# Stage A of a four-stage kernel: the inverse alternates PSUM banks by level, the scan takes keys already multiplied by the inverse, and all engine orders are new

**Profile.** How to read it: one execution, slowest core, us unless ns; L and a number is a source line. 1 busy time by engine, 2 the same in 40 slices (tenths; PEclk the granted TensorE clock), 3 DMA queues, 4 the chain that set the end, 5 groups by cost and what they waited for, 6 DMA issues and landing times.

```text
span 1141.8 us, 18111 instructions
## 1 busy us (share of the span) xinstructions
PE 985.0 (86%) x6479; PEld 740.2 (65%) x6511; DVE 766.2 (67%) x1732; ACT 534.2 (47%) x1394; POOL 684.2 (60%) x822
## 2 busy tenths in 40 slices
PE   2586788878889898989998999999999989989896
PEld 1475576777656766667666767586767675665653
DVE  2221675594988688876978588868895995691351
ACT  2104323514556544743574455745674329318244
POOL 9203773996569745973698459846894697301200
PEclk9799899999999999999999999999999999999998
DMA  4000000000400050005000500060005000500500
GB/s 81 22 1 10 1 1 10 1 1 22 72 1 2 24 79 1 1 10 94 1 1 11 89 5 1 1 102 1 2 1 93 1 2 1 93 1 1 93 1 10
DMA packets 32329, 26.90 MB, mean 24 GB/s; under 512 B 5040, under 2 KB 30192, under 8 KB 32240
## 3 DMA queue, kind: packets, MB, share of 16 engines
q1 hardware_dynamic: 32240, 25.75, 12.9%
HBM read 17.35 MB, written 8.39 MB: 23 GB/s over the span
## 4 chain that ended last, share of the span: by engine, by line
PE 57%; DVE 19%; POOL 10%; ACT 8%; issue 6%; DVEq 0%; another core or an unknown queue 0%; ACTq 0%; POOLq 0%
PE psA L1332 24%; PE psD L1332 14%; PE psC L1332 11%; PE psB L1332 6%; DVE neg_max L1292 5%; DVE acc L1219 2%; DVE space_a L1053 2%; ACT space_d L739 2%; POOL prod L643 1%; POOL space_c L441 1%; DVE bn L1037 1%; POOL space_c L443 1%; ACT space_c L739 1%; DVE attn_tok L1161 1%; PE psB L1337 1%
## 5 line engine op out<-in xcount | busy, mean ns | idle before, releaser
L1332 PE MATMUL psA<-ident 128*128 128x128 f32 x1222 | 192.7, 279 | 0.3 <-issue 0.3
L1332 PEld LDWEIGHTS psA<-ident 128*128 128x128 f32 x1222 | 176.1, 194 | 17.8 <-issue 5.4
L739 ACT ACTIVATE space_d<-psD 128x512 f32<-128x512 f32 x264 | 145.6, 597 | 66.1 <-PE psD L1332 42.0
L654 POOL TENSOR_TENSOR prod<-score,qkv 128x512 f32<-128x512 f32 x128 | 163.2, 1307 | 4.7 <-ACT score L739 4.7
L643 POOL TENSOR_TENSOR prod<-qkv 128x512 f32<-128x512 f32 x128 | 161.4, 1288 | 7.4 <-DVE qkv L1132 6.7
L1292 DVE TENSOR_REDUCE neg_max<-psD 128x1 f32<-128x512 f32 x256 | 157.7, 679 | 11.4 <-PE psD L1332 11.1
L590 POOL TENSOR_TENSOR var_eps<-mv,eps_ln 128x4 f32<-128x4 f32 x32 | 6.5, 202 | 195.7 <-DVE mv L1042 195.7
L1332 PE MATMUL psA<-space_a 128*128 128x128 f32 x576 | 81.7, 291 | 27.7 <-DVE space_a L1053 25.9
L1332 PEld LDWEIGHTS psA<-space_a 128*128 128x128 f32 x576 | 74.4, 201 | 39.0 <-DVE space_a L1053 17.3
L1332 PE MATMUL psC<-space_c 128*128 128x128 f32 x608 | 88.3, 283 | 12.4 <-POOL decay L445 8.0
L1332 PEld LDWEIGHTS psC<-space_c 128*128 128x128 f32 x608 | 77.7, 193 | 28.1 <-POOL decay L445 15.7
(11 more groups left out here) (270 smaller groups left out, 2107.6 us busy)
## 6 DMA issues: line engine op xcount, KB each, us to landing
parts<-qk_part SPq DMA_DIRECT2D x16, 384.0 KB, 2.3
q_stack<-parts SPq DMA_DIRECT2D x48, 128.0 KB, 4.3
k_stack<-parts SPq DMA_DIRECT2D x48, 128.0 KB, 7.4
x_in<-in_L_attn_x SPq DMA_DIRECT2D x8, 256.0 KB, 5.6
out<-y SPq DMA_DIRECT2D x8, 256.0 KB, 2.3
...
```

The costliest lines, as they stand in the source:

```text
L654: gp.tensor_tensor(prod_pv(j)[:, some], p[:, some], v[:, some], ALU.mult).then_inc(pv_done.sem, 1)
L739: return nc.scalar.activation(out, in_, func, **more)
L1332: return pe.matmul(out, lhsT, rhs, start=start, stop=stop)
```

**Timings so far.**

| | us |
|---|---|
| median of 3 runs | 1147.66 (1147.56 to 1151.72) |
| the profiled execution: its time | 1143.51 |
| its span | 1141.8 |
| busy in the span: PE / PEld | 985.0 (86%) / 740.2 (65%) |
| busy: DVE / ACT / POOL | 766.2 (67%) / 534.2 (47%) / 684.2 (60%) |
| chain that ended last, by engine | PE 57%, DVE 19%, POOL 10%, ACT 8%, issue 6% |
| 611 idle matmuls of 128x128 (most of 1222 records of psA<-ident) | 192.7 busy |

**Task.**

```python
def _delta_scan(q, k, v, beta):
    def step(S, inp):
        q_t, k_t, v_t, b_t = inp
        Sk = jnp.einsum('bij,bj->bi', S, k_t)
        S = S + b_t[:, None, None] * (v_t - Sk)[:, :, None] * k_t[:, None, :]
        o_t = jnp.einsum('bij,bj->bi', S, q_t)
        return (S, o_t)
...
h = _rmsnorm(x, norm1_w)
q = h @ Wq
k = h @ Wk
k = k / jnp.maximum(jnp.linalg.norm(k, axis=-1, keepdims=True), 1e-12)
v = h @ Wv
v = _ema_scan(v, jax.nn.sigmoid(alpha_logit))
beta = jax.nn.sigmoid(h @ beta_w + beta_b)[..., 0]
attn_out = _delta_scan(q, k, v, beta)
x = x + attn_out @ Wo
h2 = _rmsnorm(x, norm2_w)
mlp = jax.nn.silu(h2 @ w_gate) * (h2 @ w_up) @ w_down
return x + mlp
...
x = _layernorm(x + _L0_attn_ref(x, ...))
x = _layernorm(x + _L0_ffn_ref(x, ...))
x = _layernorm(x + _L1_attn_ref(x, ...))
x = _layernorm(x + _L1_ffn_ref(x, ...))
```

**Patch.**

- Levels of the inverse: the product p of level l goes to bank l % 2 of stage A's two instead of always to bank 1. The product for `inv` goes to the other bank and that for `invT` to the same one as p. PE waits only for `inv` before p of the next level, and for `invT` after it; VectorE's two copies become steps of their own.
- The scan: v is turned to token rows in one transpose of four blocks during the last level, and ScalarE scales it by -beta into `v_neg`. The keys times the inverse are formed for chunks 1 to 3 by three products and one copy of ScalarE (`kbiT`). A chunk is then the product invT*v_neg plus kbiT*state, accumulated, and ScalarE's copy to `delta`; VectorE's step `resid` is gone. In each batch stage A has 17 products or transposes of 128x128 in the scan instead of 14.
- The banks behind the scan change places.
- The orders of all engines are written anew. `PE_ORDER` holds 905 F instead of 611; behind the last A of the last batch it holds 463 instead of 280.

```diff
--- before
+++ after
@@ -47,56 +47,59 @@
 PE_ORDER = (
-    "AFFAAASASAAAAAAFFAAFFAAFFAAFFAAFFAAFFAFAFAFFAFAFAFFAFAFAFFAFAFFAFFFFFFFFFFFFAFFAAAFFFFFFFFFFFFFFFFFF"
...
+    "AFFAAASASAAAAAAAAFFFAAAFFFAAAFFFAAAFFFAAAAAAAFFAFAFFAFAFAFFFFAFFFFFFFFFFFFFFFFFFFFAFFFFAAAFFFFFFFFFF"
...
@@ -261,10 +264,11 @@
         knT, kbT, qT, nLT, inv, invT, v_alpha, vT = (space_a[:, i, :] for i in range(8))
         knT, kbT, qT, nLT, inv, invT = (a.rearrange("p (c n) -> p c n", c=NT) for a in (knT, kbT, qT, nLT, inv, invT))
         outT = v_alpha.rearrange("p (c n) -> p c n", c=NT)
+        kbiT = kbT
         gate_th, hidT = space_a[:, 0:2, :], space_a[:, 2:4, :]
         kb = tile4("kb")
         join_p = tile4("join_p")
-        resid = tile4("resid")
+        v_neg = tile4("v_neg")
         k_ms = sb("k_ms", [P, NT])
         beta_th = sb("beta_th", [P, NT])
         neg_beta = sb("neg_beta", [P, NT])
@@ -363,7 +367,8 @@
         inv_done, invT_done = sig("inv_done", LEVELS - 1), sig("invT_done", LEVELS)
         p_ps, p_done = sig("p_ps", LEVELS - 1), sig("p_done", LEVELS - 1)
         inv_ps, invT_ps = sig("inv_ps", LEVELS - 2), sig("invT_ps", LEVELS - 1)
-        resid_ps, resid_done = sig("resid_ps", NT), sig("resid_done", NT)
+        vtok_ps, kbiT_ps = steps("scan_ps", 2)
+        v_scaled, kbiT_done = steps("scan_done", 2)
         delta_ps, delta_done = sig("delta_ps", NT), sig("delta_done", NT)
         state_ps, state_done = sig("state_ps", NT - 1), sig("state_done", NT - 1)
         outT_ps, aw_ps, down_ps = steps("out_ps", 3)
@@ -447,6 +452,10 @@
         def decays_on_pool(b):
             return b < B - 1
 
+        def level_bank(l):
+
+            return l % 2
+
         def prod_qk(j):
             return prod[:, j % 2, :].rearrange("p (h g d) -> p h g d", g=NH1, d=HD1)
 
@@ -809,15 +818,24 @@
                 yield
                 for l in range(1, LEVELS):
                     act.wait_ge(p_ps.sem, p_ps.at(b, l))
-                    fire(half_columns(join_p[:, :, :], l, 0), half_columns(bank4(psA, 1), l, 0), ACT.Copy
+                    fire(half_columns(join_p[:, :, :], l, 0), half_columns(bank4(psA, level_bank(l)), l, 0), ACT.Copy
                          ).then_inc(p_done.sem, 1)
                     yield
+                act.wait_ge(vtok_ps.sem, vtok_ps.at(b))
+                for c in range(NT):
+                    last = fire(v_neg[:, c, :], bank4(psA, 1)[:, c, :], ACT.Copy, scale=neg_beta[:, c:c + 1])
+                last.then_inc(v_scaled.sem, 1)
+                yield
                 for c in range(NT):
                     act.wait_ge(delta_ps.sem, delta_ps.at(b, c + 1))
-                    fire(delta[:, c, :], psA[:, 1, 0:P], ACT.Copy).then_inc(delta_done.sem, 1)
-                    yield
+                    fire(delta[:, c, :], psA[:, 0, 0:P], ACT.Copy).then_inc(delta_done.sem, 1)
+                    yield
+                    if c == 0:
+                        act.wait_ge(kbiT_ps.sem, kbiT_ps.at(b))
+                        fire(kbiT[:, 1:NT, :], bank4(psA, 1)[:, 1:NT, :], ACT.Copy).then_inc(kbiT_done.sem, 1)
+                        yield
                 act.wait_ge(outT_ps.sem, outT_ps.at(b))
-                fire(outT, bank4(psA, 0), ACT.Copy, scale=-1.0).then_inc(outT_done.sem, 1)
+                fire(outT, bank4(psA, 1), ACT.Copy, scale=-1.0).then_inc(outT_done.sem, 1)
                 yield
                 act.wait_ge(ms_done[1].sem, ms_done[1].at(b))
                 act.wait_ge(x1_done.sem, x1_done.at(b))
@@ -1089,27 +1107,23 @@
                     if l < LEVELS - 1:
                         dve.wait_ge(inv_ps.sem, inv_ps.at(b, l))
                         hold()
-                        take_half(inv, join, l, 0, bank4(psA, 0)).then_inc(inv_done.sem, 1)
+                        take_half(inv, join, l, 0, bank4(psA, 1 - level_bank(l))).then_inc(inv_done.sem, 1)
+                        yield
                     dve.wait_ge(invT_ps.sem, invT_ps.at(b, l))
                     hold()
-                    take_half(invT, joinT, l, 1, bank4(psA, 1)).then_inc(invT_done.sem, 1)
-                    yield
-                for c in range(NT):
-                    dve.wait_ge(resid_ps.sem, resid_ps.at(b, c + 1))
-                    ve.tensor_scalar(resid[:, c, :], psA[:, 0, 0:P], neg_beta[:, c:c + 1], None, ALU.mult
-                                     ).then_inc(resid_done.sem, 1)
-                    yield
-                    if c < NT - 1:
-                        dve.wait_ge(state_ps.sem, state_ps.at(b, c + 1))
-                        if c == 0:
-                            ve.tensor_copy(state[:, 1, :], psA[:, 1, P:2 * P]).then_inc(state_done.sem, 1)
-                        else:
-                            dve.wait_ge(state_done.sem, state_done.at(b, c))
-                            ve.tensor_tensor(state[:, c + 1, :], psA[:, 1, P:2 * P], state[:, c, :], ALU.add
-                                             ).then_inc(state_done.sem, 1)
-                        yield
+                    take_half(invT, joinT, l, 1, bank4(psA, level_bank(l))).then_inc(invT_done.sem, 1)
+                    yield
+                for c in range(NT - 1):
+                    dve.wait_ge(state_ps.sem, state_ps.at(b, c + 1))
+                    if c == 0:
+                        ve.tensor_copy(state[:, 1, :], psA[:, 0, P:2 * P]).then_inc(state_done.sem, 1)
+                    else:
+                        dve.wait_ge(state_done.sem, state_done.at(b, c))
+                        ve.tensor_tensor(state[:, c + 1, :], psA[:, 1, P:2 * P], state[:, c, :], ALU.add
+                                         ).then_inc(state_done.sem, 1)
+                    yield
                 dve.wait_ge(aw_ps.sem, aw_ps.at(b))
-                ve.tensor_tensor(x1[:, :, :], bank4(psA, 1), x_in[:, :, :], ALU.add).then_inc(x1_done.sem, 1)
+                ve.tensor_tensor(x1[:, :, :], bank4(psA, 0), x_in[:, :, :], ALU.add).then_inc(x1_done.sem, 1)
                 yield
 
                 for a in range(2):
@@ -1404,12 +1418,17 @@
 
 
                 for l in range(1, LEVELS):
+                    here, other = level_bank(l), 1 - level_bank(l)
                     pe.wait_ge(inv_done.sem, inv_done.at(b, l))
+                    for c in range(NT):
+                        last = mm(bank4(psA, here)[:, c, :], nLT[:, c, :], inv[:, c, :])
+                    last.then_inc(p_ps.sem, 1)
+                    yield
                     pe.wait_ge(invT_done.sem, invT_done.at(b, l))
-                    for c in range(NT):
-                        last = mm(bank4(psA, 1)[:, c, :], nLT[:, c, :], inv[:, c, :])
-                    last.then_inc(p_ps.sem, 1)
-                    free_bank[0] = 0 if l > 1 else None
+                    if l == LEVELS - 1:
+                        pe.wait_ge(vT_done.sem, vT_done.at(b))
+                        turn(bank4(psA, other), vT.rearrange("p (c n) -> p c n", c=NT)).then_inc(vtok_ps.sem, 1)
+                    free_bank[0] = other if 1 < l < LEVELS - 1 else None
                     yield
                     free_bank[0] = None
                     pe.wait_ge(p_done.sem, p_done.at(b, l))
@@ -1417,48 +1436,47 @@
                         pe.wait_ge(at_done.sem, at_done.at(b))
                     if l < LEVELS - 1:
                         for c in range(NT):
-                            last = mm(bank4(psA, 0)[:, c, :], invT[:, c, :], join_p[:, c, :])
+                            last = mm(bank4(psA, other)[:, c, :], invT[:, c, :], join_p[:, c, :])
                         last.then_inc(inv_ps.sem, 1)
                     for c in range(NT):
-                        last = mm(bank4(psA, 1)[:, c, :], join_p[:, c, :], invT[:, c, :])
+                        last = mm(bank4(psA, here)[:, c, :], join_p[:, c, :], invT[:, c, :])
                     last.then_inc(invT_ps.sem, 1)
                     yield
-                pe.wait_ge(vT_done.sem, vT_done.at(b))
                 pe.wait_ge(invT_done.sem, invT_done.at(b))
-                for c in range(NT):
-
-                    if c:
-                        pe.wait_ge(resid_done.sem, resid_done.at(b, c))
-                    mm_v = mm(psA[:, 0, 0:P], tile_of(vT, c), ident[:, :], stop=(c == 0))
-                    if c:
-                        pe.wait_ge(state_done.sem, state_done.at(b, c))
-                        mm_v = mm(psA[:, 0, 0:P], knT[:, c, :], state[:, c, :], start=False)
-                    mm_v.then_inc(resid_ps.sem, 1)
+                pe.wait_ge(v_scaled.sem, v_scaled.at(b))
+                mm(psA[:, 0, 0:P], invT[:, 0, :], v_neg[:, 0, :]).then_inc(delta_ps.sem, 1)
+                for c in range(1, NT):
+                    last = mm(bank4(psA, 1)[:, c, :], kb[:, c, :], invT[:, c, :])
+                last.then_inc(kbiT_ps.sem, 1)
+                yield
+                for c in range(NT - 1):
+                    pe.wait_ge(delta_done.sem, delta_done.at(b, c + 1))
```

(99 more changed lines are left out.)

**Forecast.** Stage A's waits bound the first batch; then PE, busy 106 of about 115 us per batch. Gains of 7, 5 and 18 us, less 4 for added products and 4 for interleaving, gave 1126 us, 1106 to 1150 in 8 of 10 cases.

**Effect.** Faster: a run takes 1.4% less time than it did.

| | us |
|---|---|
| before, median of 15 executions | 1147.66 (1141.51 to 1155.13) |
| after, median of 15 executions | 1141.23 (1123.82 to 1150.08) |
| ratio after / before | 0.9861, 95% interval 0.9821 to 0.9900 |
| the same comparison repeated with the experiments below | 0.9919, 0.9887 to 0.9951 (median 1135.94 against 1146.44) |

The first ratio is that of the six fastest of the 15 executions after, as the other nine lie over 1.5% above the fastest one; over all 15 the ratio of the means is 0.9922 (1139.5 against 1148.5 us), as in the repeat. So the kernel is about 0.8% faster, and 1.4% by its fastest executions alone.

A forecast was written before the change was run, and what follows sets the result against it.

The forecast's parts named there:

- The wait before each level's product: Stage A's inverse: PE's 0.72 us wait for the copy of invT goes, five times per batch, 3.6 us.
- The scan's turn through resid: Stage A's scan: 0.93 of a chunk's 2.66 us, VectorE's resid, goes four times, 3.7 us, less 0.3 allowed for keys product and copy.
- The second batch, 5 us: Stage A's second batch, with only B beside it, gains 5 us of the 7 us shorter chain.
- The other six, 3 us each: The remaining six batches gain about 3 us each, 18 us, since PE has some 9 us idle in 115.
- The three added products of each batch, 4 us on the path: Three added PE products of about 0.22 us per batch, 5 us in all, 4 counted on the path.
- The cost of the new interleaving, 4 us: The new interleaving of the orders with its added idle matmuls gives back 4 us.
- The strongest other side: 294 more idle matmuls, 65 us of PE, ahead of needed products; half costing gives 32 us, about 1158 us; slower 0.14.

**Why the prediction was right, and where its sum was not.**

**The main cause.** PE no longer waits for VectorE's copy of invT before each level's product p in stage A's inverse. With this one wait put back into the finished kernel, the time rose from 1135.9 to 1148.6 us, level with the kernel before (ratio 1.001, 0.998 to 1.004; by the ratios to the kernel before that ran beside each, the wait costs about 10 of these 13 us), and PE's waiting ahead of these products over the whole span from 7 to 14 us back to 27, where the kernel before has 26. With only this wait taken out of the kernel before, and the banks alternated for it, in its old orders, the time fell from 1146.4 to 1139.9 us (ratio 0.994, 0.992 to 0.996), most of the 0.8% (0.992, 0.989 to 0.995) that the whole change gained in the same series. What the shorter scan and the new orders add is less sure. The new orders carry the gain further in the early batches: with the new code in the old orders stage A's scan of the second batch was over 7 us earlier than before, with the whole change 13 to 17 us. At the end it shows clearly only with idle matmuls taken out: the whole change with 611 of them, as many as before, measured 0.985 (0.980 to 0.990, four executions). The new code in the old orders gave 0.2% (1142.7 us), but with 81 fewer idle matmuls and a granted clock of 0.956 against 0.970, so it does not show what the chain is worth there.

The forecast of 1126 us with a range of 1106 to 1150, faster at 0.74, had the direction and the mechanism right and the size too large: of the 22 us forecast, 9 came by all executions (0.992 of 1147.66 is 1138 us) and 16 by the fastest six (0.986, 1132 us).

**The wait before each level's product.** The forecast took away 0.72 us five times in each batch. In the first batch a level fell from 4.38 to 3.42 us, by 0.96: the step was right and a little small.

**The scan's turn through resid.** The forecast took 0.93 us off each chunk of the scan, for VectorE's step `resid`. A chunk fell from 2.66 to 1.73 us: exact in the first batch. With both, the first batch's scan was over 7 to 9 us earlier in the traces, against 7 forecast. That the scan's part reaches the end was not shown: with the inverse's wait put back, the shorter scan in the new orders left no gain.

**The second batch, 5 us.** The lead, by which the scan of a batch is over earlier than in the kernel before, grew from 7 to 9 us to 13 to 17 us there, so this batch gave 6 to 8 us.

**The other six, 3 us each.** This is the term that was mis-sized. The third batch gave 4 to 14 us by itself: the lead reached 29 us. The fourth took most of it back, to 7 us or less, and in the last batch the lead was 5 to 13 us, where the forecast's terms add up to 30 before deductions. In part the lead in the third batch was borrowed: up to the end of its scan the new string of PE holds 22 steps of stage B and 17 of stage C, the old one 26 and 21. Up to the end of the fourth scan both hold 45, 42 and the same 76 of stage D, so the new order has those eight steps more to do in between, and 78 idle matmuls instead of 29. Of the idle matmuls, the kernel with every third one kept shows a part: there the fourth scan ended 136 us behind the third, against 140 to 141 us with all of them and 119 us before. The first batch's output too is stored later, at 384 to 392 us instead of 380 to 381. The rest of what the fourth batch takes back is open; no run moved these steps alone.

**The three added products of each batch, 4 us on the path.** They were not measured by themselves.

**The cost of the new interleaving, 4 us.** Of this term, 3 us were measured. Behind the last batch of stage A the kernel takes 271 to 272 us where all orders with 280 idle matmuls there take 267.5 to 269; with 463 it takes 3 us more. Thinning them to 280 took it back; taking two thirds of all idle matmuls out lost it again, as the granted clock of the tail fell from 1.00 to 0.93.

**What the forecast did not have: a stall of VectorE.** In two of three traces of the new kernel one VectorE product of 128x128, 0.29 us at its shortest, was held for 9.8 us while GpSimd ran eight products back to back. Two traces of the same kernel, one with the stall and one without, were 0.8 us apart before it and 7.8 us behind it: it cost 7 us there. PE waited over 6 us and its granted clock in those 20 us was 0.83 instead of 1.00; it fell only once PE was idle, so here the low clock is a result of the stall and not a cause beside it. Such stalls may be a part of why executions of the new kernel spread from 1124 to 1150 us. That is not shown: only traced executions can be told apart by it, and a stall of 7 us is far less than the spread of 26.

Against the trace stands what the Trainium skill states, "SBUF — State Buffer", section "Who interferes with whom": a VectorE instruction with two SBUF inputs contends with a GpSimd instruction that reads SBUF, and the one that issues second is blocked until the first is finished. Most of these products agree with it, with 0.3 to 1.4 us, at most one GpSimd product of 1.2 us. The 9.8 us do not: the VectorE instruction was kept out through eight in a row, and the measurement decides.

**The strongest other side**, 294 more idle matmuls costing 32 us of PE, did not come: they cost 3 us behind the last batch of stage A, and 9 us lie between the medians with 611 and 905 of them, which is within the spread. Each added 0.23 us to PE's busy time, near the 0.22 us of the forecast, so most of these 68 us must have filled time in which PE waited anyway.
